# An attention stack in staggered slots on eight cores: the first input streams loaded, split and cast in another order

## What was changed

Streams 0, 1 and 2 are now loaded once (64 partitions), streams 3 to 5 still twice; streams 2 and 3 get loads of their own, and the loads of the weights of layers 1 and 2 are two transfers, put between them. The small `ln` load goes ahead of the first layer's value weights. VectorE makes the low parts of streams 0, 1 and 2, GpSimd those of 3, 4 and 5. ScalarE casts stream 2 after it has copied the keys of unit 1, stream 3 after the first exponentials, and streams 4 and 5 after the second; before, 2 and 3 stood at the start of slot 0 and 4 and 5 at the start of slot 1. The two clearings of `q_lo` on VectorE move from slots -1 and 0 to slots 1 and 2. TensorE no longer subtracts the high part of the keys of unit 1 (VectorE makes both heads' low parts there, as for unit 0).

```diff
-        x_loaded = [sem(f"x{s}_loaded") for s in range(3)]
-        w12_loaded = sem("w12_loaded")
+        x_loaded = [sem(f"x{s}_loaded") for s in range(5)]
+        w12_loaded = [sem(f"w{l}_loaded") for l in range(1, LAYERS)]
@@ def pe_subtracts(k):
-            return 0 < k < STREAMS
+            return 1 < k < STREAMS
+        def loaded_once(k):
+            return k < 3
@@
-        x_loads = ((0, 1), (1, 2), (2, STREAMS))
+        x_loads = ((0, 1), (1, 2), (2, 3), (3, 4), (4, STREAMS))
+        def x_part(k):
+            return slice(0, E0) if loaded_once(k) else slice(0, 2 * E0)
@@ SyncE, loads
-                sp.dma_start(x_t[:, cols], x[:, cols]).then_inc(x_loaded[i], 16)
+                sp.dma_start(x_t[x_part(first), cols], x[x_part(first), cols]).then_inc(x_loaded[i], 16)
+            def load_w12(l):
+                sp.dma_start(w12_in[:, l - 1, :, :].rearrange("p n d -> p (n d)"),
+                             w12[:, (l - 1) * 4 * D:l * 4 * D]).then_inc(w12_loaded[l - 1], 16)
             load_x(1)
+            sp.dma_start(ln_in[:].rearrange("p a b -> p (a b)"), ln).then_inc(ln_loaded, 16)
             sp.dma_start(w0_vr_in[:], w0_vr).then_inc(w0_loaded[1], 16)
-            sp.dma_start(ln_in[:].rearrange("p a b -> p (a b)"), ln).then_inc(ln_loaded, 16)
             load_x(2)
-            sp.dma_start(w12_in[:].rearrange("p l n d -> p (l n d)"), w12).then_inc(w12_loaded, 16)
+            load_x(3)
+            load_w12(1)
+            load_x(4)
+            load_w12(2)
@@ GpSimd, copy_x0_lo
-                before, count = (None, (affine_built, 2 * (LAYERS - 1)), (x0_lo_copied, 2), (x0_lo_copied, 3),
-                                 (probs_done[1], 1), (x0_lo_copied, 5))[k]
-                pool.wait_ge(before, count)
+                if k == 3:
+                    pool.wait_ge(affine_built, 2 * (LAYERS - 1))
+                if k == 4:
+                    pool.wait_ge(probs_done[1], 1)
+                pool.wait_ge(x0_lo_copied, k)
@@ GpSimd, slot
                     for n in first_inputs(k):
-                        if n > 0:
+                        if not loaded_once(n):
                             copy_x0_lo(n)
@@ ScalarE, copy_x_hi
-                    parts = slice(0, E0) if k == 0 else slice(0, 2 * E0)
+                    parts = x_part(k)
@@ ScalarE, slot
-                if k in (0, 1):
-                    for n in first_inputs(k):
-                        copy_x_hi(n)
...
                 if k == -1:
                     copy_x_hi(1)
+                if k == 0:
+                    copy_x_hi(2)
...
                 if exists(now):
                     exp(now)
+                if k == 0:
+                    copy_x_hi(3)
+                if k == 1:
+                    copy_x_hi(4)
+                    copy_x_hi(5)
@@ VectorE
-            def copy_first_x_lo():
-                dve.wait_ge(x_hi_copied, 1)
-                hi, lo = x_columns(x0, 0)[0:E0], x_columns(x0, 0)[E0:]
-                dve.tensor_tensor(lo, x_t[0:E0, 0:tiles(0) * P], hi, ALU.subtract).then_inc(x0_lo_copied, 1)
+            def copy_x0_lo(k):
+                at = STREAM_START[k] * P
+                dve.wait_ge(x_hi_copied, k + 1)
+                hi, lo = x_columns(x0, k)[0:E0], x_columns(x0, k)[E0:]
+                dve.tensor_tensor(lo, x_t[0:E0, at:at + tiles(k) * P], hi, ALU.subtract).then_inc(x0_lo_copied, 1)
@@ VectorE, slot
                 if k == -1:
-                    copy_first_x_lo()
+                    copy_x0_lo(0)
                     a_low(0)
...
                 if k == 0:
                     vr_weights_low(0)
-                    zero_q_lo(1)
                 if exists(after):
                     for h in range(1 if pe_subtracts(after) else 0, H):
                         copy_y_lo(after, h, h + 1)
-                if k == -1:
-                    zero_q_lo(0)
+                if k in (-1, 0):
+                    copy_x0_lo(k + 2)
                 if k == READ_OUT_SLOT + 1:
                     read_out_sums()
+                if k in (1, 2):
+                    zero_q_lo(k - 1)
@@ TensorE
-                pe.wait_ge(w12_loaded, 16)
+                pe.wait_ge(w12_loaded[l - 1], 16)
@@ subtract_y_high
-                if k == 1:
+                if k == 2:
                     pe.wait_ge(masks_built, 5)
```

## The computation

```python
def _mha(x, Wq, Wk, Wv, Wr, lnw, lnb, H, no):      # x: (512, 40, 64), later (512, 40, 128)
    q, k, v = (heads(Wq), heads(Wk), heads(Wv))    # H = 2 heads of no = 64
    att = jax.nn.softmax(jnp.einsum('bhfd,bhgd->bhfg', q, k) / np.sqrt(no), axis=-1)
    o = jnp.einsum('bhfg,bhgd->bhfd', att, v)
    o = o.transpose(0, 2, 1, 3).reshape(Bx, Fx, H * no)
    o = jax.nn.relu(o + jnp.einsum('bfi,oi->bfo', x, Wr))
    mu = jnp.mean(o, axis=-1, keepdims=True)
    var = jnp.mean((o - mu) ** 2, axis=-1, keepdims=True)
    return (o - mu) * jax.lax.rsqrt(var + LN_EPS) * lnw + lnb

for layer in range(3):
    h = _mha(h, ...)
return _sigmoid(h.reshape(512, -1) @ Wf.T + bf)
```

## Where the time went without the edit

| | |
|---|---|
| time, median of 3 runs | 120.94 us (120.1 to 128.75) |
| profiled execution: time | 121.44 us |
| profiled execution: span of the slowest core | 119.7 us (all cores: 114.8 to 119.7) |
| busy share of the span | PE 85%, DVE 87%, ACT 78%, POOL 73% |
| granted TensorE clock, mean of that core | 0.945 |

### One profiled run, no edit

How to read it: one execution, slowest core, us unless ns; L and a number is a source line. 1 busy time by engine, 2 the same in 40 slices (tenths; PEclk the granted TensorE clock), 3 DMA queues, 4 the chain that set the end, 5 groups by cost and what they waited for, 6 DMA issues and landing times. The chain is left out here.

```text
span 119.7 us, 3984 instructions; the slowest of 8 cores (114.8 to 119.7 us)
## 1 busy us (share of the span) xinstructions
PE 101.4 (85%) x1413; PEld 81.6 (68%) x1413; DVE 103.8 (87%) x353; ACT 93.9 (78%) x256; POOL 87.5 (73%) x147
## 2 busy tenths in 40 slices
PE   4884399999997999999999999999999997688000
PEld 0331375798795978689798988878797986567000
DVE  6661637799999999999999999999999999999930
ACT  4442969799899998989897898989898878389400
POOL 6544775639999989798867999697998473992900
PEclk9998559999999999999999999999999999999955
DMA  3895000000000000000000000000000000000000
GB/s 77 160 304 201 4 0 0 5 3 8 3 0 0 5 0 5 0 0 5 0 3 8 0 5 0 5 0 0 0 5 0 5 5 5 0 3 0 0 0 0
DMA packets 1131, 2.48 MB, mean 21 GB/s; under 512 B 288, under 2 KB 856, under 8 KB 1112
## 3 DMA queue, kind: packets, MB, share of 16 engines
q1 hardware_dynamic: 1032, 2.14, 6.3%
q10 hardware_dynamic: 80, 0.09, 0.4%
HBM read 2.23 MB, written 0.00 MB: 19 GB/s over the span
## 5 line engine op out<-in xcount | busy, mean ns | idle before, releaser
L385 POOL TENSOR_TENSOR probs<-expd,rsum_own 120x480 f32<-120x480 f32 (+1 forms) x36 | 32.5, 925 | 1.4
L396 POOL TENSOR_TENSOR rstd<-var_eps,minus_half 120x4 f32<-120x4 f32 (+1 forms) x18 | 17.2, 957 | 7.8 <-ACT var_eps L546 7.7
L498 ACT ACTIVATE y_hi<-y_ps 128x480 f16<-128x480 f32 (+1 forms) x36 | 18.4, 538 | 5.0 <-PE y_ps L920 3.8
L973 PE MATMUL s_ps<-y_hi,q_hi 128*128 128x80 f16 x198 | 21.6, 206 | 0.0
L973 PE MATMUL s_ps<-y_lo,q_hi 128*128 128x80 f16 x198 | 21.6, 206 | 0.0
L402 POOL TENSOR_SCALAR normed<-o_sb,neg_mean,rstd 120x128 f32<-120x128 f32 x44 | 19.3, 452 | 2.1 <-POOL rstd L396 2.1
L714 DVE TENSOR_TENSOR pt_lo<-pt_ps,pt_hi 120x480 f16<-120x480 f32 (+3 forms) x25 | 19.6, 806 | 0.3 <-ACT pt_hi L524 0.2
L671 DVE TENSOR_TENSOR y_lo<-y_ps,y_hi 128x480 f16<-128x480 f32 (+1 forms) x31 | 17.7, 602 | 2.4 <-ACT y_hi L498 2.3
L973 PEld LDWEIGHTS s_ps<-y_hi,q_hi 128*128 128x128 f16 x198 | 18.8, 102 | 1.4 <-ACT y_hi L498 0.9
L973 PEld LDWEIGHTS s_ps<-y_lo,q_hi 128*128 128x128 f16 x198 | 18.8, 102 | 0.5 <-issue 0.3
L524 ACT ACTIVATE pt_hi<-pt_ps 120x480 f16<-120x480 f32 (+1 forms) x36 | 17.6, 557 | 0.0
(11 more groups left out here) (128 smaller groups left out, 301.6 us busy)
## 6 DMA issues: line engine op xcount, KB each, us to landing
x_t<-in_x SPq DMA_DIRECT2D x1, 900.0 KB, 8.6
w_in<-in_w SPq DMA_DIRECT2D x1, 512.0 KB, 9.6
x_t<-in_x SPq DMA_DIRECT2D x1, 240.0 KB, 3.4
read_out_in<-in_read_out SPq DMA_DIRECT2D x1, 180.5 KB, 9.6
w_qk_in<-in_w_qk SPq DMA_DIRECT2D x1, 128.0 KB, 2.4
w_vr_in<-in_w_vr SPq DMA_DIRECT2D x1, 128.0 KB, 4.0
x_t<-in_x ACTq DMA_DIRECT2D x1, 90.0 KB, 3.0
ln_in<-in_ln SPq DMA_DIRECT2D x1, 2.0 KB, 5.5
```

The lines of the kernel that those rows point to most:

```text
L385: pool.tensor_tensor(probs[:, half * TILES:half * TILES + nt, :, :], expd[:, k % 2, own, :].rearrange("p a (s f) -> p a s f", s=1).to_broa ...
L396: pool.tensor_tensor(rstd[:, k % NORM_BUFS, 0:nt], var_eps[:, k % 2, 0:nt], minus_half[:, 0:nt], ALU.pow).then_inc(rstd_done, 1)
L498: act.activation(y_hi[:, h, 0:cols], y_ps[:, h * 512:h * 512 + cols], ACT.Copy).then_inc(y_hi_copied, 1)
L973: ins = pe.matmul(s_ps[:, t * H * F:(t + 1) * H * F], xs, y, start=(s == 0 and m == 0), stop=(s == SPT - 1 and m == len(parts) - 1))
```

## Timing with the edit

The kernel now needs 3.3% less time.

| | before | changed |
|---|---|---|
| time, median | 121.06 us (120.10 to 128.75, 4 runs) | 116.59 us (115.63 to 117.43, 4 runs) |
| ratio, with its 95% interval | | 0.967 [0.960, 0.974]: faster |
| profiled execution: span of the slowest core | 119.7 us | 113.9 us |
| spans of all cores in it | 114.8 to 119.7 us | 113.3 to 113.9 us |
| bytes read from HBM | 2.23 MB | 1.99 MB |

A forecast was written before the change was run, and what follows sets the result against it. TensorE and VectorE are full from about 24 us, so the end is set by that work plus when the pipeline has filled. Gains of 3.2 to 3.5 us less about 0.7 net 2.5 to 3 of about 120.5: 117.8 us, within 116.5 to 119.7.

The forecast's parts named there:

- The change acts on the filling alone: Pipeline filling, before about 24 us: the change acts only there, and time saved should reach the end nearly whole.
- Two waits go: In the filling: TensorE's 2.01 us for GpSimd's low part of stream 1, ScalarE's 3.84 us for the large x load.
- Slot 1 gains 3.2 to 3.5 us: Slot 1: keys of unit 1 start at about 8.5 instead of 10.55, their copies end near 10.5 instead of 14.1.
- up to 1 us more if the clock stays: Unit 1's scores: up to 1 us more if the clock no longer falls to 0.52 in 12 to 18 us.
- the scores would begin near 12: Unit 1's scores begin near 12, against 15.5, with VectorE owing both heads' low parts.
- 0.7 us is given back in slots 1 and 2: Slots 1 and 2: two moved 0.69 us clearings, casts of streams 4 and 5, GpSimd's low parts; about 0.7 us back.
- The strongest way to the other side: Slots 1 and 2: delayed low parts and clearings eat 3.3 us and 2.5 more, 123.5 us; slower by over 2%: 0.05.

## Afterwards

### Why the forecast was right in its direction, and where its terms were wrong

The forecast was 2.5 to 3 us saved of about 120.5, all of it in the filling, for a likeliest time of 117.8 us within 116.5 to 119.7. Measured were 116.59 us.

**What set the time.** The kernel became 3.3% faster (ratio 0.967 [0.960, 0.974]) because of the loads. With the new transfers alone in the old kernel the ratio was 0.975 [0.968, 0.983]; with everything but the new transfers it was 0.999 [0.995, 1.004]. Before, one 900 KB transfer held streams 2 to 5, and 512 KB of later weights queued behind it. ScalarE's cast of stream 2, with unit 1's key copies behind it, stood until the first had landed whole (10.2 to 11.3 us), and the second landed 8.6 to 9.8 us after its issue. Now stream 2's 120 KB, stream 3's 240 KB and the 256 KB of layer 1's weights have semaphores of their own and go ahead of the rest.

**Why this is worth more than the waits alone: the clock.** Before, TensorE stood 1.9 to 3.6 us for the copies of unit 1's keys, and on six of eight cores its granted clock fell to 0.5, the 1.2 GHz level, for part of 11 to 19 us. The fourth unit (unit 3; measured where VectorE starts on the maxima of its scores) then began at 26.3 to 27.9 us there, and at 25.1 and 25.7 on the two cores that kept 2.4 GHz. After the change the clock was 1.00 on all cores in the filling and that unit began at 23.6 to 24.2. The slowest core sets the time, so it counts what the worst core loses. Filling TensorE's idle time with products of zeros, with all waits left in, kept the clock on seven cores and gave 0.986 [0.975, 0.997] by itself. The latest of these seven began the fourth unit at 26.2 us; on the one core where the clock fell it began at 27.9 again. So of the 3.7 us from 27.9 to 24.2, about 1.7 are the clock's and 2.0 the waits' (an estimate from the latest cores of one execution each). The Trainium skill ("TensorE: Matmul & The Clock Gate", Part 1) says that the array's default is the throttled state and that activity releases it, and in the section on HAM oscillation that waits for DMA between products can bring the half rate back. The traces agree: 0.51 and 0.50 in the two stretches after TensorE's 3.25 us wait for the weights in the kernel without the new loads, 1.00 in the whole filling with them. They do not agree wait by wait: in the first of these kernels another core kept 1.00 over a wait of 2.79 us, and a third lost it after 2.07.

**The forecast's steps, one by one.**

- *The change acts on the filling alone, and what is saved there reaches the end.* Right: from the fourth unit's maxima to the end of the core it takes 89.5 to 89.9 us on seven cores before and 89.5 to 89.7 on all cores after. The eighth core before took 92.0, because the write of its output ended 2 us later than on the others.
- *Two waits go: TensorE's 2.01 us for GpSimd's low part of stream 1, ScalarE's 3.84 us for the large load, which held up the copies of unit 1's keys.* Both went, but the forecast leaves out what queues behind the large load. Moving the casts behind the key copies, alone, frees ScalarE (the copies start at 9.8 to 10.4 instead of 12.0 to 13.1 us), but TensorE then waits up to 1.9 us for the 512 KB of weights, and the ratio is 0.982 [0.967, 0.996]. The first wait was read from the slowest core's page alone: there `ln` had landed late, and the affine matrices that GpSimd builds ahead of that low part began at 7.77 us; on the other cores that wait was 0.3 to 1.3 us. With `ln` loaded early, GpSimd's low part of stream 1 cost the keys 0.24 to 0.36 us, so VectorE's hand in it was worth about that.
- *Slot 1 gains 3.2 to 3.5 us, and up to 1 us more if the clock stays.* The slowest core measured 4.4 us (17.72 to 13.30), near the sum of both; where the clock was kept before as after, slot 1 gained 2.7 us (core 3: 15.57 to 12.86) and 3.3 us (core 1: 16.14 to 12.85). The clock is the term that was too small: it stands beside the sum as an "if", and the net of 2.5 to 3 us counts next to nothing of it (3.2 to 3.5 less 0.7 is 2.5 to 2.8), while it measured about 1.7 us. (The forecast has unit 1's scores begin at 15.5 us before; their first product in the trace stands at 15.88.) That the scores would begin near 12 came true on that core, at 12.07, but by luck: the forecast put it down to VectorE's two low parts, which were done at 10.6; TensorE still waited 1.96 us, until 11.08, for the weights of layer 1, and its products with them came first.
- *0.7 us is given back in slots 1 and 2.* Too small by over half where the clock was kept: from unit 1 to unit 3 core 3 took 9.5 us before and 11.4 after, 1.9 us given back, and core 1 9.5 and 11.2. On the slowest core, where the low clock had made these slots longer before, it was 0.4 us (10.0 to 10.4). Slot 2 took 5.4 to 5.9 us after the change; with casts and clearings put back it took 5.3, as before, so these two, of which the clearing holds VectorE for 0.69 us, cost up to 0.6 us there. Slot 1 did not get shorter by that (4.95 to 5.5 us; with the loads alone 4.25 to 4.4). In it the first probabilities come late on six cores. GpSimd waits for VectorE's low part of stream 2, which stands behind both low parts of unit 1's keys, then makes stream 3's, and only then the probabilities; TensorE waits for these before it can transpose them:

```profile
12.12 1.09 POOL L365 TENSOR_TENSOR x<-x_t,x 64x480 f16<-64x480 f32 x1 [4.97 <-DVE x L668]
13.30 0.22 POOL L389 TENSOR_TENSOR rsum_own<-rsum,in_sample 120x18 f32<-120x18 f32 x1
13.59 1.54 POOL L401 TENSOR_TENSOR probs<-expd,rsum_own 120x360 f32<-120x360 f32 x2
14.53 0.49 PE L1007 MATMUL pt_ps<-ident,probs 120*120 120x120 f32 x3 [0.59 <-POOL probs L401]
```

  (The changed kernel, core 3: GpSimd is 4.97 us idle behind VectorE.) On cores 2 and 4 TensorE does not wait for them; there VectorE is busy nearly without a gap from unit 1's maxima to unit 2's, with the 0.69 us clearing among its work, and slot 1 took 5.0 us. With the new loads alone GpSimd makes the three low parts in one go while it has nothing else to do (core 0 of that kernel), and the probabilities start a microsecond earlier, though unit 1's maxima are 0.9 us later:

```profile
7.63 3.57 POOL L356 TENSOR_TENSOR x<-x_t,x 64x480 f16<-64x480 f32 x3 [0.47 <-ACT x L464]
12.23 0.22 POOL L380 TENSOR_TENSOR rsum_own<-rsum,in_sample 120x18 f32<-120x18 f32 x1 [1.03 <-DVE rsum L706]
12.52 1.54 POOL L392 TENSOR_TENSOR probs<-expd,rsum_own 120x360 f32<-120x360 f32 x2
```

- *The strongest way to the other side: delays in slots 1 and 2 eat the whole gain and 2.5 us more, 123.5 us.* The delays are real, but at 1.7 to 1.9 us where the clock was kept they are far from that. (The 123.5 counts from about 121 us; from the 120.5 of the likeliest time it would be 123.0.)
- *117.8 us.* Measured 116.59. The direction and the place were right; the clock's share was too small by more than the give-back was, so the sum came out 1.2 us too high. The two errors point opposite ways, and the time lies 0.1 us inside the fast edge of the range, so that it lies inside is in part luck.

**What stays open.** Nothing in the profiled executions shows that the rest of the change adds to the new loads: the fourth unit began at 23.0 to 24.3 us with the loads alone and at 23.6 to 24.2 with everything, and the last core issued the write of its output at 111.9 and 111.7 us. In steps: with VectorE's low parts, the single loads of streams 1 and 2 and unit 1's subtraction gone from TensorE, but casts and clearings at their old places, that unit began at 24.1 to 25.1, about 1 us later than with the loads alone; the later casts and clearings then brought back about half a microsecond. Whether all of it together helps at all can't be told from the times, whose intervals (0.968 to 0.983, and 0.960 to 0.974) overlap. Which of the new transfers counts most was not tried by itself. The later casts alone came out faster (0.982 [0.967, 0.996]) than all of the change but the loads (0.999 [0.995, 1.004]); TensorE's unbroken wait for the weights was longer in the second (1.3 to 3.25 us against 0.3 to 1.9) and the clock fell on more cores (five against two), but which edit makes the difference was not tried.

### What to carry to other kernels

Here the first cast from a 900 KB load could start only when all of it had landed, so a load is best cut where its first users are and issued in the order of first use; look also at what queues behind it, because a wait taken from one engine comes back on another as soon as the next transfer is late. Read the granted clock in the filling of a pipeline on every core, not only on the page's: a wait that idles TensorE there can cost twice, and the slowest core pays for all. And when one engine's idle time holds side work (here GpSimd's low parts), moving that work to an engine that is busier can hand the saved time back one slot later.

### What was not expected of the hardware

- The same program, at the same place, kept the clock on two cores and lost it on six, while the casts behind the large load began at 10.2 to 11.3 us. One core kept it after TensorE had waited 3.0 us for the key copies, another lost it after 2.4, so the same code ends its filling 2.8 us apart on cores of one chip.
- The write of the output, 0.3 KB, took 1.9 to 2.3 us from its issue to the end of the core's span on most cores, but 3.9 to 4.4 us on one core in each of four of the eight profiled executions (4.4 in the kernel before, 3.9 with the new loads alone). Since the slowest core sets the time, one such write moves it by up to 2 us, as much as the waits were worth.
- Cutting the loads did not make them faster: the busiest slice of the span moved 304 GB/s before and 277 with the cut loads alone, at the same 2.23 MB from HBM, and the traffic reached further, with 76 GB/s in the fifth slice against 4. The Trainium skill ("DMA: Bandwidth & Descriptors", Rules for kernel authors) advises transfers of 1 MiB or more where bandwidth is wanted, and these rows do not speak against it; yet the kernel with x in pieces of 240 to 420 KB and the later weights in pieces of 256 KB was 2.5% faster, because what is needed first landed first.
